# Product operand read straight from SBUF; matmul banks regrouped; gathers released by events of their own

## What was changed

The copy into `pa` is gone, and VectorE multiplies two SBUF operands in every product. The freed bank, `pc`, takes the second layer and the top layers, and `pt` holds transposes alone. The lookup of the small tables writes into the first-layer bank that the current chunk does not use, one half in chunk 1 and the other in chunk 2 of a tile, instead of two `pq` banks; TensorE waits for VectorE to have read each half before the next chunk writes that bank. The wait for the copy of the contraction moves from the middle of a chunk to just before the next contraction. Each gather waits for one event of TensorE, now also matmuls of the second layer, the top layers and the contraction.

```diff
-        pa = pb("pa", [P, NPA, NB])
+        pc = pb("pc", [P, NB])
+        THIRDS = (9, 19, 29)
...
-                if k >= 2 and n == 0:
-                    sp.wait_ge(s_a, k - 1)
-                if k >= 2 and n:
-                    sp.wait_ge(s_pairs, PAIR_OPS * (k - 2) + USES[n - 1])
+                if k >= 2:
+                    sp.wait_ge(s_pairs, PAIR_OPS * (k - 2) + USES[n])
...
+            def turn_of(t, f):
+                if f < 7:
+                    k, e = BPT * (t - 3) + 2, f
+                elif f < 14:
+                    k, e = BPT * (t - 3) + 3, f - 7
+                elif f < 21:
+                    k, e = BPT * (t - 2), f - 14
+                else:
+                    k, e = BPT * (t - 2) + 1, f - 21
+                if k < BPT:
+                    if k >= 0 and e < 7:
+                        pool.wait_ge(s_main, J * k + e + 1)
+                    return
+                u, cc = k // BPT, k % BPT
+                if cc == 1:
+                    if 3 <= e < 6:
+                        pool.wait_ge(s_z2_part, len(THIRDS) * (u - 1) + e - 2)
+                    elif e == 6:
+                        pool.wait_ge(s_z2, u)
+                    elif e == 9:
+                        pool.wait_ge(s_g, k)
+                    else:
+                        pool.wait_ge(s_main, J * k + {0: 1, 1: 3, 2: 4, 7: 6, 8: 7}[e])
+                elif e == 3 and (cc or u >= 2):
+                    pool.wait_ge(s_mlp, 3 * (u - 2) + 3 if cc == 0 else 3 * (u - 1) + cc - 1)
+                elif e == 6:
+                    pool.wait_ge(s_g, k)
+                else:
+                    pool.wait_ge(s_main, J * k + {0: 1, 1: 3, 2: 4, 3: 5, 4: 6, 5: 7}[e])
...
-                    product = TURN * (t - 2) - TURN // 2 + TURN * f // NG
-                    if product > 0:
-                        pool.wait_ge(s_main, product)
+                    turn_of(t, f)
...
-                    last = nc.tensor.matmul(pt[:, 0:P], w1[:, f, :], g_sb[:, f, :], start=f == 0, stop=f == F - 1)
+                    last = nc.tensor.matmul(pc[:, 0:P], w1[:, f, :], g_sb[:, f, :], start=f == 0, stop=f == F - 1)
+                    if f in THIRDS:
+                        last.then_inc(s_z2_part, 1)
...
+                if cc in (2, 3) and t + 2 < TILES:
+                    pe.wait_ge(s_sel, 2 * (t + 2) + cc - 1)
                 main(k, 0)
                 main(k, 1)
                 main(k, 2)
                 if k:
-                    top_read(k - 1)
                     transpose_h(k - 1)
-                if k >= 2:
-                    pe.wait_ge(s_ga, k - 1)
                 if cc == 1 and t + 2 < TILES:
-                    candidates(t + 2, 0, QC[0])
-                    candidates(t + 2, 1, QC[1])
+                    candidates(t + 2, 0, ph[:, (k + 1) % 2, :])
+                if cc == 2 and t + 2 < TILES:
+                    candidates(t + 2, 1, ph[:, (k + 1) % 2, :])
...
                 if k:
-                    pe.wait_ge(s_hT, k)
+                    top_read(k - 1)
...
-                    if cc == 1 and t + 2 < TILES:
-                        pe.wait_ge(s_sel, 2 * (t + 2) + 2)
+                    if k >= 2:
+                        pe.wait_ge(s_ga, k - 1)
                     contract(k - 1)
...
-                if not late:
-                    copy_a(k + 2)
...
-                if v == 0:
-                    dve.wait_ge(s_a, k + 1)
-                for n in loads if v == 0 else [v] + loads:
+                for n in [v] + loads:
                     dve.wait_ge(s_sh[k % 2][n], 16 * (k // 2) + 16)
...
-                x = (sh[:, k % 2, v, :] if v else pa[0:R, k % NPA, :]).unsqueeze(1).to_broadcast([R, len(loads), NB])
+                x = sh[:, k % 2, v, :].unsqueeze(1).to_broadcast([R, len(loads), NB])
...
-                if cc == 2 and t + 2 < TILES:
-                    masked(t + 2, 1, QC[1])
+                if cc == 3 and t + 2 < TILES:
+                    masked(t + 2, 1, ph[:, 1, :])
                     picked(t + 2, 1)
```

More of the change, by code:

```diff
@@ L26 @@
 PAIR_OPS = len(GROUPS)
-USES = tuple(max(e for e in range(PAIR_OPS) if any(n in ab for ab in GROUPS[e])) + 1 for n in range(1, NL))
+USES = tuple(max(e for e in range(PAIR_OPS) if any(n in ab for ab in GROUPS[e])) + 1 for n in range(NL))
 SROWS = F + max(max(b, b + q * (SH - 1)) for b, q in LOADS)
@@ L36 @@
 ROUND_OF = (0, 0, 1, 1, 2, 2)
-NPA = 1
 M1, M2 = 4, 2
@@ L122, in build @@
         pq = pb("pq", [P, 4, NB])
-        QC = (1, 3)
+        first = (pq[:, 1, :], pq[:, 3, :])
         TURN = J * BPT
+        THIRDS = (9, 19, 29)
         s_ids = [sem("s_ids0"), sem("s_ids1")]
@@ L133, in build @@
         s_sh = [[sem(f"s_sh{b}_{n}") for n in range(NL)] for b in range(2)]
-        s_a = sem("s_a")
         s_pairs, s_main = sem("s_pairs"), sem("s_main")
@@ L139, in build @@
         s_g, s_ga = sem("s_g"), sem("s_ga")
+        s_z2_part = sem("s_z2_part")
         s_z2, s_z1c, s_z2c = sem("s_z2"), sem("s_z1c"), sem("s_z2c")
@@ L262, in candidates @@
                     for a in range(PARTS):
-                        last = nc.tensor.matmul(pq[:, q, o * P:(o + 1) * P], oneh[:, n * P:(n + 1) * P], tabs[:, n, a, :],
+                        last = nc.tensor.matmul(q[:, o * P:(o + 1) * P], oneh[:, n * P:(n + 1) * P], tabs[:, n, a, :],
                                                 start=a == 0, stop=a == PARTS - 1)
@@ L310, in mlp @@
                     for m in range(M1):
-                        o, w = pt[:, m * P:(m + 1) * P], slice(m * P, (m + 1) * P)
+                        o, w = pc[:, m * P:(m + 1) * P], slice(m * P, (m + 1) * P)
                         nc.tensor.matmul(o, wt1_sb[:, 0, w], z[:, 0, :], start=True, stop=False)
@@ L318, in mlp @@
                         for a in range(M1):
-                            last = nc.tensor.matmul(pt[:, e * P:(e + 1) * P], wt2_sb[:, a, e * P:(e + 1) * P],
+                            last = nc.tensor.matmul(pc[:, e * P:(e + 1) * P], wt2_sb[:, a, e * P:(e + 1) * P],
                                                     u1[:, a, :], start=a == 0, stop=a == M1 - 1)
@@ L323, in mlp @@
                     for a in range(M2):
-                        last = nc.tensor.matmul(pt[0:1, 0:P], wt3_sb[:, a:a + 1], u2[:, a, :],
+                        last = nc.tensor.matmul(pc[0:1, 0:P], wt3_sb[:, a:a + 1], u2[:, a, :],
                                                 start=a == 0, stop=a == M2 - 1)
@@ L373, in _ @@
                         pe.wait_ge(s_sel, half + 1)
-                    candidates(t, half, QC[half])
+                    candidates(t, half, first[half])
             pe.wait_ge(s_sel, 4)
@@ L382, in _ @@
             k, t = CHUNKS - 1, TILES - 1
-            top_read(k)
             transpose_h(k)
@@ L386, in _ @@
             contract(k)
+            top_read(k)
             mlp(t - 1, 2)
@@ L396, in copy @@
                 return nc.scalar.activation(o, i, ACT.Copy)
[L398 to L404, removed]
             def turn(t):
@@ L449, in copy_z2 @@
                 act.wait_ge(s_z2, t + 1)
-                copy(z[:, 1, :], pt[:, 0:P]).then_inc(s_z2c, 1)
+                copy(z[:, 1, :], pc[:, 0:P]).then_inc(s_z2c, 1)
             def mlp_out(t, part):
@@ L454, in mlp_out @@
                 if part == 0:
-                    last = nc.scalar.activation(u1.rearrange("p m b -> p (m b)"), pt[:, :], ACT.Relu)
+                    last = nc.scalar.activation(u1.rearrange("p m b -> p (m b)"), pc[:, :], ACT.Relu)
                 elif part == 1:
                     for e in range(M2):
-                        last = nc.scalar.activation(u2[:, e, :], pt[:, e * P:(e + 1) * P], ACT.Relu,
+                        last = nc.scalar.activation(u2[:, e, :], pc[:, e * P:(e + 1) * P], ACT.Relu,
                                                     bias=b2_sb[:, e:e + 1])
@@ L462, in mlp_out @@
                         act.wait_ge(s_out[t % 2], 16 * (t // 2))
-                    last = copy(y[:, t % 2, :], pt[0:1, 0:P])
+                    last = copy(y[:, t % 2, :], pc[0:1, 0:P])
                 last.then_inc(s_act, 1)
@@ L479, in slot @@
                 t, cc = k // BPT, k % BPT
-                late = k in (BPT - 2, BPT - 1)
                 if k:
@@ L492, in slot @@
                     copy_hT(k - 1)
-                    copy_a(BPT)
-                    copy_a(BPT + 1)
                 if cc != 2:
@@ L514, in _ @@
             turn(0)
-            copy_a(0)
             high(0, 0)
-            copy_a(1)
             high(0, 1)
@@ L553, in masked @@
                 mask = inblk[:, t, OG * half:OG * half + OG, :]
-                nc.vector.tensor_tensor(sel[:, :, :, :], pq[:, q, :].rearrange("p (f r d) -> p f r d", f=OG, r=NR),
+                nc.vector.tensor_tensor(sel[:, :, :, :], q[:, :].rearrange("p (f r d) -> p f r d", f=OG, r=NR),
                                         mask.unsqueeze(3).to_broadcast([P, OG, NR, D]), ALU.mult).then_inc(s_sel, 1)
@@ L603, in chunk @@
```

(6 more changed lines are left out.)

## The computation

```python
# ids (2048, 39), 39 tables of rows of 16 floats, B=2048 samples, F=39 fields, D=16
e = jnp.stack([tbl_f[ids[:, f]] for f in range(39)], axis=1)          # (2048, 39, 16)
h1 = jnp.einsum('bfd,bqd,hfq->bhd', e, e,  W0.reshape(128, 39, 39))    # first layer
h2 = jnp.einsum('bfd,bqd,hfq->bhd', e, h1, W1.reshape(128, 39, 128))   # second layer
z = jnp.concatenate([h1, h2], axis=1).sum(axis=2)                      # (2048, 256)
h = jnp.concatenate([z, dense_ctx], axis=1)                            # (2048, 272)
h = jnp.maximum(h @ W_top1 + b_top1, 0.0)
h = jnp.maximum(h @ W_top2 + b_top2, 0.0)
y = h @ W_top3                                                         # (2048, 1)
```

## The kernel as it stood

| what | value |
|---|---|
| median of 3 runs | 802.97 us (801.73 to 807.33) |
| profiled execution, its own time | 803.13 us |
| its span | 801.3 us |
| TensorE busy, from 200 to 300 and from 400 to 500 us | 99.07 and 99.10 us of 100 |
| granted TensorE clock, from 60 to 100, 100 to 200, 400 to 500 us | 0.83, 0.91, 1.00 |
| GpSimd busy, from 400 to 500 us | 78.05 us, 73 gathers; none after 700 us |
| VectorE products with both operands from SBUF, two of the groups | 78.3 us (x64) and 43.8 us (x64) |
| ScalarE copies into `pa` | 38.4 us (x64), idle before them 87.7 us |
| VectorE waits for `sh` loads, from 200 to 700 us | 88.4 us |
| TensorE waits for `pairs_lo`, from 200 to 700 us | 12.4 us |
| chain that ended last, by engine | PE 47%, DMA 21%, DVE 9%, POOL 7%, SPq 6% |

### Its profile

One profiled execution on the slowest core, in us unless ns is written; L12 is line 12 of the kernel. 1 busy time (PEld: TensorE's weight loads), 2 busy tenths in 40 slices (PEclk: granted clock), 3 DMA queues, 4 the chain that ended last, 5 costly groups with the idle time before them and its releaser, 6 DMA issues.

```text
span 801.3 us, 15464 instructions
## 1 busy us (share of the span) xinstructions
PE 695.2 (87%) x5856; PEld 578.0 (72%) x5856; DVE 564.4 (70%) x548; ACT 420.4 (52%) x561; POOL 544.2 (68%) x500
## 2 busy tenths in 40 slices
PE   1105779789999999989999999989998999899988
PEld 1103558568888878778797878778886879688867
DVE  5607767577969697887878696868797697749610
ACT  0014454464757475664657484836665565737441
POOL 6778777777877777777877777777787777600000
PEclk9998789899999999999999999989999999989998
DMA  5857678768878686877787887778676877666200
GB/s 139 236 90 142 110 166 143 129 117 160 162 138 169 110 186 118 172 131 180 126 173 127 168 153 161 142 130 173 115 167 123 185 125 165 126 147 157 53 1 1
DMA packets 228552, 110.51 MB, mean 138 GB/s; under 512 B 176924, under 2 KB 186260, under 8 KB 228270
## 3 DMA queue, kind: packets, MB, share of 16 engines
q1 hardware_dynamic: 211854, 101.83, 54.1%
q0 software_dynamic: 15872, 4.09, 14.5%
q10 hardware_dynamic: 752, 3.62, 1.3%
HBM read 96.19 MB, written 13.28 MB: 137 GB/s over the span
## 4 chain that ended last, share of the span: by engine, by line
PE 47%; DMA 21%; DVE 9%; issue 8%; POOL 7%; SPq 6%; ACT 1%; DVEq 0%; POOLq 0%; ACTq 0%
DMA sh<-shifted 17%; PE pt L303 12%; POOL rows L252 7%; PE ph L291 7%; PE ph L293 6%; PE ph L292 6%; DVE pairs_lo L591 5%; PE pq L282 4%; SPq L183 4%; PE ph L297 4%; DMA rows<-tbl,idx 3%; DVE raws L584 2%; PE pt L270 2%; PE pq L263 2%; SPq L158 2%
## 5 line engine op out<-in xcount | busy, mean ns | idle before, releaser
L252 POOL DMA_INDIRECT rows<-tbl,idx x496 | 544.0, 1097 | 153.2 <-issue 122.2
L584 DVE TENSOR_TENSOR raws<-pa,sh 117x1024 f32<-117x1024 f32 x128 | 156.6, 1224 | 162.5 <-DMA sh<-shifted 155.2
L291 PE MATMUL ph<-pairs_hi,w_hi 117*128 117x512 f32 x384 | 191.3, 498 | 74.2 <-DVE pairs_lo L591 74.1
L396 ACT ACTIVATE pairs_hi<-raws 117x1024 fp32r<-117x1024 f32 x192 | 195.0, 1048 | 89.9 <-DVE raws L584 89.9
L591 DVE TENSOR_TENSOR pairs_lo<-raws,pairs_hi 117x1024 fp32r<-117x1024 f32 x192 | 233.6, 1218 | 11.4 <-ACT pairs_hi L396 10.2
L291 PEld LDWEIGHTS ph<-pairs_hi,w_hi 117*128 117x128 f32 x384 | 74.1, 193 | 115.6 <-issue 55.8
L293 PE MATMUL ph<-pairs_lo,w_hi 117*128 117x512 f32 x384 | 154.6, 403 | 0.0
L292 PE MATMUL ph<-pairs_hi,w_lo 117*128 117x512 f32 x384 | 154.3, 402 | 0.0
L303 PEld LDWEIGHTS pt<-g_sb,w 128*128 128x128 f32 x1248 | 143.9, 194 | 3.6 <-issue 2.4
L303 PE MATMUL pt<-g_sb,w 128*128 128x128 f32 x1248 | 144.1, 277 | 2.0 <-ACT g_sb L396 2.0
L396 ACT ACTIVATE g_sb<-pq 128x1280 f32<-128x1280 f32 x64 | 79.4, 1240 | 29.5 <-PE pq L282 27.8
(11 more groups left out here) (47 smaller groups left out, 470.6 us busy)
## 6 DMA issues: line engine op xcount, KB each, us to landing
sh<-shifted SPq DMA_DIRECT2D x320, 234.0 KB
rows<-tbl,idx POOLq DMA_INDIRECT x496
shifted<-rows SPq DMA_DIRECT2D x64, 80.0 KB
fieldwise<-turned SPq DMA_DIRECT2D x16, 312.0 KB
xd<-fieldwise SPq DMA_DIRECT2D x128, 39.0 KB
blk<-blocks SPq DMA_DIRECT2D x16, 250.0 KB
w<-w1t ACTq DMA_DIRECT2D x1, 2496.0 KB, 10.2
wt_sb<-wt ACTq DMA_DIRECT2D x2, 512.0 KB, 11.2
```

Of the source, the lines that this page charges most:

```text
L252: pool.indirect_dma_start(rows[:, p, f, :], None, tables[f][:, :], bass.IndirectOffsetOnAxis(ap=idx[:, t, f:f + 1], axis=0)).then_inc(done ...
L291: nc.tensor.matmul(o, w0_hi[:, n, :], hi, start=start, stop=False)
L396: return nc.scalar.activation(o, i, ACT.Copy)
L584: nc.vector.tensor_tensor(o, x, sh[:, k % 2, loads[0]:loads[-1] + 1:step, :], ALU.mult).then_inc(s_pairs, 1)
```

## On the chip

The kernel needs nearly the same time, 0.46% more.

The changed kernel takes 807.14 us (median) against 802.17 us for the kernel before in the same comparisons: ratio 1.0046, 95% interval 1.0024 to 1.0067. It is slower, but by about 4 us by that ratio (5.0 us between the medians) where 20 us were forecast. The ratio leaves out executions more than 1.5% above a kernel's fastest; the medians count them.

What follows compares the result with a forecast made beforehand. The prediction took the back-to-back gathers on GpSimd as the bound, with TensorE following. It summed 803 us + 23 for longer gathers - 3 for removed copies and waits = 823 us, range 792 to 848.

Steps and rivals of the forecast that it cites:

- TensorE follows the gathers: TensorE, 99% busy from 200 to 500 us, waits through landing, stores, loads and VectorE on back-to-back gathers; 31 take 43.3 us.
- a gather is held by a VectorE operation with two SBUF inputs: On GpSimd, a gather started inside such an operation took 1.96 us, ending about 0.9 us after it; with PSUM input 0.94.
- the gathers' excess grows in proportion to the SBUF-only work, by 34 us: Gather time over 0.94 us each, 78 us, grows by 156.6/356 as PSUM products become SBUF ones: about 34 us.
- two thirds of the excess reach the end: Of the 34 us growth in gather time, some two thirds were expected on the path: 23 us.
- the new events would rarely hold a gather: The gathers' new waits for TensorE events should rarely hold one, since GpSimd already runs behind its old counts; no time charged.
- the lookup's waits are hidden: The new waits of the small-table lookup mostly fall behind work that was needed anyway; no time charged.
- the removed copies bring 3 us: Removing ScalarE's 38.4 us of copies and a few TensorE waits was credited with 3 us, as ScalarE had room.

## Review

### Why the forecast had the direction and missed the size

**The main cause.** The time of this kernel is set by GpSimd's run of 496 gathers, not by TensorE, and the change hardly alters the length of that run: it leaves the number of gathers alone, and their busy time went only from 544.0 to 550.9 us. So the time moved by only 0.46% (0.24 to 0.67%). That the run sets the pace is shown by two kernels. Against the changed kernel, two more gathers in each of 14 tiles put the last one 40.1 us later, and two fewer put it 37.9 us earlier; against the kernel before, the first was 4.97% slower and the second 3.36% faster, with TensorE then busy for 498.81 us of 500. In all six kernels with 496 gathers, the span ended 99 to 105 us after the last gather started.

**That TensorE follows the gathers: right.** The forecast called TensorE 99% busy from 200 to 500 us; it was so in two of the three stretches and 96.84% from 300 to 400 us, 98.3% in all. And yet the chain of waits of the kernel before ran from back-to-back gathers over a landing, the sync queue's stores and the loads to VectorE and TensorE (start, duration, what):

```profile
414.50 0.94 POOL rows L252
415.45 0.30 issue
415.75 1.42 POOL rows L252
...
417.48 6.07 DMA rows<-tbl,idx
...
423.56 0.57 SPq L158
...
427.26 7.74 DMA sh<-shifted
...
435.24 1.08 issue
436.32 1.23 DVE pairs_lo L591
...
437.59 0.50 PE ph L291
```

Taking gathers away confirmed the chain and showed the busy share to mislead: with two fewer in each of 14 tiles the span fell by 31.5 us.

**That a gather is held by a VectorE operation with two SBUF inputs: right as a mechanism.** For each gather, take the VectorE operation that began last before it and was still running. Over the whole timeline before, none of 96 gathers that started inside a product with a PSUM input took over 0.1 us longer than the usual 0.945 us; of 40 that started inside the short SBUF product all did. After, 153 started inside the long products, which now read SBUF: the 79 that started more than 0.2 us before the product's end were all held, the 74 that started later were not. Held gathers ended 0.81 to 0.83 us after the end of the product or low part that held them, in all eight profiles; the forecast had read about 0.9 us where its lines give 0.81. The Trainium skill, page "SBUF — State Buffer", section "Who interferes with whom", says that VectorE with two SBUF inputs contends with a GpSimd instruction that reads SBUF, and with at most one such input, outside its two-port modes, it does not; the trace agrees (79 held, and 0 of 96). The same section infers that such a two-input operation does not stall the making of descriptors. Here the gather, which reads its indices in SBUF, was held, and the measurement decides.

**That the gathers' excess grows in proportion to the SBUF-only work, by 34 us: the step that failed.** The excess is the gathers' time over the usual 0.945 us each. The work of VectorE with both operands in SBUF grew by 156 us, the excess by 6.9 us in the two profiles of before and after. Scaling it by the work takes every such operation to hold gathers as often as before. They don't. By the operation that held them, gathers lost 9.8 us to the long SBUF products (1,024 columns), 41.8 us to the low parts and 19.5 us to the short product (512 columns) before, and 34.0, 21.8 and 20.3 us after: the long products, which now all read SBUF, took 24.2 us more, and the low parts between them gave 20.0 us back. The other kernels show the same: with products from PSUM the low parts cost 37.6 to 43.1 us and the long SBUF products 9.5 to 10.4 us, in three profiles; with all products from SBUF it is 18.0 to 23.6 and 29.4 to 34.0 us, also in three.

The timeline shows why. A gather that is held ends 0.82 us behind the operation, and the next starts 0.30 us later. In one case after the change a product ran from 423.87 to 425.08 us, and the gather that it held ended at 425.91 us. VectorE's next operation ran from 425.00 to 426.21 us, so that the next gather, from 426.20 us, fell on its last moment and took its bare 0.94 us. From there a gather and its gap take 1.25 us, and VectorE's operations in a run of work start 2.48 to 2.50 us apart by pairs, so that several gathers in a row go free. Over the whole profile after, 303 gathers started inside a long SBUF product, a low part or the short product, and 159 of them in its last 0.17 us, where none is held. No run was made that breaks this step, so the step itself is read from the timelines and not tested.

**That two thirds of the excess reach the end: too low.** With two more gathers in each of 14 tiles 38.7 of 40.1 us reached the profiled span.

**That the new events would rarely hold a gather: right.** The longest wait before a gather from 200 to 700 us is 0.3 us with the events, and taking all events out gave 0.22% over before (-0.07 to 0.52%), not to be told from the whole change.

**That the lookup's waits are hidden: borne out so far as it can be measured.** The lookup alone gave 0.08% (-0.24 to 0.39%).

**That the removed copies bring 3 us: not seen.** Taking out the 38.4 us of ScalarE copies together with their PSUM operand, alone, made the kernel 0.51% slower (0.18 to 0.84%); no run takes out the copies and keeps the operand. In the whole change ScalarE only waited longer: for VectorE's products 56.6 us before and 115.1 us after, from 200 to 700 us.

**What stays open.** Of the parts, reading the products from SBUF is the only one whose loss alone is clear of zero. With the lookup and events but products from PSUM the ratio was 1.0024 (0.9993 to 1.0054), so a share of theirs can't be excluded. A gather took 1.097, 1.103 and 1.091 us on average in the three profiled kernels with products from PSUM, and 1.111, 1.092, 1.099, 1.111 and 1.114 us in the five with all products from SBUF, the two with more and fewer gathers among them. The means differ by 8.4 ns, which over 496 gathers makes 4.2 us, about the size of the loss; but single profiles differ by more than that. With the copy gone, the sync queue must also wait for VectorE's products before it reloads the first shifted block. With products from SBUF alone its waits for VectorE were 71.8 us from 200 to 700 us, against 75.6 us before, so no loss is seen there; in the whole change they were 92.9 us. How the last 4 us come about is therefore not settled.

### What to carry to other kernels

An engine that issues transfers back to back, with nothing but its fixed gap between them, can set the pace while the matmul engine shows 99% busy. Adding and taking away a few transfers told here, in two runs, which of the two it was. A cost that comes from two engines meeting need not be in proportion to the work that can meet: here a gather held by one operation let the next ones pass. Read in the timeline how the starts lie to one another before you scale it.

### What the runs showed of the hardware that was not expected

Gathers 1.25 us apart and VectorE operations starting 2.48 to 2.50 us apart by pairs fall into step, and 44% more VectorE work with two SBUF inputs moved the gathers' busy time only from 544.0 to 550.9 us. A gather held by a product or low part ended 0.81 to 0.83 us after the end of that operation, in every profile. Held gathers took up to 2.35 us where 0.94 us is usual. The VectorE products took 1,223 and 1,224 ns whether one operand came from PSUM or both from SBUF; only the other engine felt the difference.
